# The last pair of tiles of an attention layer: an earlier closing block, parts in buffers of their own, and casts on two engines

**Trace summary.** How to read it: one execution, slowest core, us unless ns; L and a number is a source line. 1 busy time by engine, 2 the same in 40 slices (tenths; PEclk the granted TensorE clock), 3 DMA queues, 4 the chain that set the end, 5 groups by cost and what they waited for, 6 DMA issues and landing times. The chain is left out here.

```text
span 711.2 us, 12017 instructions
## 1 busy us (share of the span) xinstructions
PE 688.1 (97%) x3904; PEld 383.4 (54%) x3904; DVE 496.8 (70%) x1008; ACT 432.4 (61%) x665; POOL 149.4 (21%) x157
## 2 busy tenths in 40 slices
PE   4899999999999999999999999999999999999986
PEld 3666545555555555555555555555555555555543
DVE  7967655677776777677776766677776767677752
ACT  6766425755675667655675666656575676556571
POOL 1599980302002030302003030301103030300000
PEclk9999999999999999999999999999999999999998
DMA  8933984889999999999999999989999999998575
GB/s 313 349 107 72 216 196 121 216 209 221 229 214 228 221 228 213 223 221 204 233 223 218 207 222 231 240 213 227 223 216 203 224 216 231 215 223 147 128 148 133
DMA packets 298968, 147.92 MB, mean 208 GB/s; under 512 B 269504, under 2 KB 282560, under 8 KB 298944
## 3 DMA queue, kind: packets, MB, share of 16 engines
q1 hardware_dynamic: 298944, 147.62, 93.1%
HBM read 76.28 MB, written 4.19 MB: 113 GB/s over the span
## 5 line engine op out<-in xcount | busy, mean ns | idle before, releaser
L542 PE MATMUL ps_o<-v_hl,parts_t 128*128 128x512 f16 x1024 | 347.4, 380 | 6.0 <-DMA parts_t<-parts 6.0
L544 PE MATMUL ps_o<-v_hl,parts_t 128*128 128x256 f16 x1024 | 280.0, 273 | 0.0
L1012 DVE TENSOR_TENSOR parts<-prob,parts 128x1024 f16<-128x1024 f32 x128 | 163.1, 1274 | 128.0 <-ACT parts L785 128.0
L542 PEld LDWEIGHTS ps_o<-v_hl,parts_t 128*128 128x128 f16 x1024 | 100.5, 98 | 127.5 <-DMA parts_t<-parts 8.1
L775 ACT ACTIVATE prob<-prob,exp_bias,exp_scale 128x1024 f32<-128x1024 f32 x128 | 158.8, 1240 | 1.1
L785 ACT CAST parts<-prob 128x1024 f16<-128x1024 f32 x128 | 133.9, 1046 | 28.5 <-DMA parts_t<-parts 26.2
L819 ACT COPY ps_s<-ps_s 128x512 f32<-128x512 f32 x56 | 31.9, 570 | 174.4 <-DVE p_max L976 169.7
L976 DVE CUSTOM_DVE_ANT_0 prob<-ps_s,prob,p_max 128x512 f32<-128x512 f32 x154 | 114.9, 747 | 25.2 <-issue 18.8
L544 PEld LDWEIGHTS ps_o<-v_hl,parts_t 128*128 128x128 f16 x1024 | 100.5, 98 | 35.2
L377 POOL TENSOR_TENSOR gf<-gf 128x128 f32<-128x128 f32 x14 | 9.0, 645 | 443.2 <-ACT gf L793 443.2
L483 PE MATMUL ps_s<-ht_hi,ga 128*128 128x512 f16 x168 | 63.7, 379 | 0.3 <-DVE p_max L963 0.3
(11 more groups left out here) (126 smaller groups left out, 815.7 us busy)
## 6 DMA issues: line engine op xcount, KB each, us to landing
prob<-in_adj_dram SPq DMA_DIRECT2D x128, 512.0 KB, 4.7
x_out<-in_x_dram SPq DMA_DIRECT2D x32, 128.0 KB, 4.4
out_dram<-x_out SPq DMA_DIRECT2D x32, 128.0 KB, 4.1
prob<-in_x_dram SPq DMA_DIRECT2D x7, 512.0 KB, 8.2
parts_t<-parts SPq DMA_TRANSPOSE x128, 4.9
prob<-in_x_dram SPq DMA_DIRECT2D x2, 256.0 KB, 2.8
w_in<-in_L_gnn_W_Q_dram SPq DMA_DIRECT2D x1, 256.0 KB, 4.5
w_in<-in_L_gnn_W_K_dram SPq DMA_DIRECT2D x1, 256.0 KB, 5.0
```

The costliest lines, as they stand in the source:

```text
L542: nc.tensor.matmul(ps_o[:, j % 2, :], parts_t[:, q, 0, col, :], v_hl[:, m, :], start=(m == 0), stop=False)
L544: last = nc.tensor.matmul(ps_o[:, j % 2, 0:D], parts_t[:, q, 1, col, :], v_hl[:, m, 0:D], start=False, stop=(m == TILES - 1))
L1012: nc.vector.tensor_tensor(parts[:, q % 2, 1, :], prob[:, j % ABUFS, q * PAIR:(q + 1) * PAIR], parts[:, q % 2, 0, :], ALU.subtract).then_in ...
```

**Timings so far.**

| what | value |
|---|---|
| median of 3 runs | 714.79 us |
| profiled execution | 712.97 us, span 711.2 us |
| TensorE busy | 688.1 us, 97% of the span |
| VectorE busy | 496.8 us, 70% |
| ScalarE busy | 432.4 us, 61% |
| GpSimd busy | 149.4 us, 21% |
| low part, VectorE, 128x1024 (L1012) | 1274 ns, 128 times |
| exponential, ScalarE, 128x1024 (L775) | 1240 ns, 128 times |
| high part, ScalarE, 128x1024 (L785) | 1046 ns, 128 times |
| transpose, issue to landing (median) | 4.9 us, 128 times |

**Task.**

```python
h = relu(layernorm(x))                     # x: 4096 x 256, f32
scores = (h @ W_Q) @ (h @ W_K).T * adj / 16   # 4096 x 4096
out = x + softmax(scores, axis=1) @ (h @ W_V)
```

**Modification.** The last call of `turn` is written out on each engine with another order, and the closing loop is replaced. On TensorE, the products of the last pair have fewer blocks of weighing between them. On VectorE, the result of tile 28 moves behind the closing block, and the additions of block 2 stand together. Tile 29's last low part is made by GpSimd. Tiles 30 and 31 keep their parts and turned parts in the memory of `ht_hi`, `ht_lo`, `t_hi` and `t_lo`, which no product reads any more. Their first and third casts are made by VectorE. The last tile's product with the low part of the values goes to a bank of its own, so that its addition can be made ahead of the rest.

```diff
+        parts_own = (ht_hi.rearrange("p d n -> p (d n)").rearrange("p (q h m) -> p q h m", q=PAIRS, h=2), t_hi)
+        parts_t_own = (ht_lo.rearrange("p d n -> p (d n)").rearrange("p (q h b n) -> p q h b n", q=PAIRS, h=2, n=P),
+                       t_lo.rearrange("p q h (b n) -> p q h b n", n=P))
 # SyncE
+            def transpose_own(k, q):
+                sp.wait_ge(low_own, PAIRS * k + q + 1)
+                sp.dma_start_transpose(parts_t_own[k][:, q].rearrange("p h b n -> p (h b) n"),
+                                       parts_own[k][:, q].rearrange("p h m -> p (h m)")).then_inc(turned_own[k][q], 16)
-            tile(LOOPS + 1, 2, False)
-            tile(LOOPS + 1, 3, False)
-            store_tile(LOOPS + 1, 3)
+            tile(LOOPS, 4, False)
+            for q in range(PAIRS - 1):
+                transpose_pair(LOOPS, 5, q)
+                if q == 1:
+                    load_residual(LOOPS, 5)
...
+            transpose_own(0, 0)
+            transpose_own(0, 1)
+            store_tile(LOOPS, 4)
+            transpose_own(0, 2)
+            transpose_own(0, 3)
+            load_residual(LOOPS, 6)
+            transpose_own(1, 0)
+            store_tile(LOOPS, 5)
+            transpose_own(1, 1)
+            transpose_own(1, 2)
+            load_residual(LOOPS, 7)
+            transpose_own(1, 3)
+            store_tile(LOOPS, 6)
+            store_tile(LOOPS, 7)
 # GpSimd
+            pool.wait_ge(high_done, PAIRS * (TILES - 2))
+            nc.gpsimd.tensor_tensor(parts[:, q % 2, 1, :], prob[:, (TILES - 3) % ABUFS, q * PAIR:(q + 1) * PAIR],
+                                    parts[:, q % 2, 0, :], ALU.subtract).then_inc(low_pool, 1)
 # TensorE
-            for r in (6, 7):
-                weigh_values(LOOPS + 1, 1, r)
-            for j in (2, 3):
-                for r in range(CH):
-                    weigh_values(LOOPS + 1, j, r)
+            products_1_5(i, v, 3)
+            weigh_values(i, j, 6)
+            products_3_7(i, v, 2)
+            products_2_6(i, v, 3)
+            weigh_values(i, j, 7)
+            product_4(i, v, 2)
+            weigh_values(i, j + 1, 0)
+
+            products_3_7(i, v, 3)
+            weigh_values(i, j + 1, 1)
+            weigh_values(i, j + 1, 2)
+            product_4(i, v, 3)
+            for r in range(3, CH):
+                weigh_values(i, j + 1, r)
+            for q in range(PAIRS):
+                weigh_own(q)
+            for q in range(PAIRS):
+                weigh_last(q)
 # ScalarE
-            for q in (2, 3):
-                exp_pair(LOOPS + 1, 2, q)
-                high_parts(LOOPS + 1, 2, q)
-            bias_of(LOOPS + 1, 3)
-            for q in range(PAIRS):
-                exp_pair(LOOPS + 1, 3, q)
-                high_parts(LOOPS + 1, 3, q)
+            for k in range(2):
+                bias_of(LOOPS + 1, 2 + k)
+                exp_pair(LOOPS + 1, 2 + k, 0)
+                exp_pair(LOOPS + 1, 2 + k, 1)
+                high_own_parts(k, 1)
+                exp_pair(LOOPS + 1, 2 + k, 2)
+                exp_pair(LOOPS + 1, 2 + k, 3)
+                high_own_parts(k, 3)
 # VectorE
+            def split_own(k, q):
+                v = prob[:, 2 + k, q * PAIR:(q + 1) * PAIR]
+                if q % 2 == 0:
+                    dve.wait_ge(exp_done, PAIRS * (TILES - 2 + k) + q + 1)
+                    nc.vector.tensor_copy(parts_own[k][:, q, 0, :], v).then_inc(high_own, 1)
+                    dve.wait_ge(high_own, PAIRS // 2 * k + q // 2 + 1)
+                else:
+                    dve.wait_ge(high_done, PAIRS * (TILES - 2) + PAIRS // 2 * k + (q + 1) // 2)
+                nc.vector.tensor_tensor(parts_own[k][:, q, 1, :], v, parts_own[k][:, q, 0, :], ALU.subtract
+                                        ).then_inc(low_own, 1)
+            add_c12(i, v, 2)
+            add_c22(i, v, 2)
+            scale_c12(i, v, 2)
+            finish_c11(i, v, 3)
+            scale_c22(i, v, 2)
+            finish_c21(i, v, 2)
+            low_parts(i, j + 1, 2)
+
+            finish_c12(i, v, 3)
+            finish_c22(i, v, 3)
+            split_own(0, 0)
+            finish_c21(i, v, 3)
+            split_own(0, 1)
+            result(i, j)
+            split_own(0, 2)
+            split_own(0, 3)
+            result(i, j + 1)
+            for q in range(PAIRS):
+                split_own(1, q)
+            result(i, j + 2)
+            result(i, j + 3)
```

More of the change, by code:

```diff
@@ L200, in gnn_layer @@
         c22_scaled = sem("c22_scaled")
+        turned_own = [[sem(f"turned_own{k}_{q}") for q in range(PAIRS)] for k in range(2)]
+        high_own = sem("high_own")
+        low_own = sem("low_own")
+        low_pool = sem("low_pool")
+        weighed_low = sem("weighed_low")
         out_ready = sem("out_ready")
@@ L222, in main_turns @@
             body(LOOPS, 0, True)
-            body(LOOPS, 1, False)
         def block_count(i, n, b):
@@ L301, in turn @@
                 tile(i, 3 + 2 * v, more)
+            def transpose_own(k, q):
+                sp.wait_ge(low_own, PAIRS * k + q + 1)
+                sp.dma_start_transpose(parts_t_own[k][:, q].rearrange("p h b n -> p (h b) n"),
+                                       parts_own[k][:, q].rearrange("p h m -> p (h m)")).then_inc(turned_own[k][q], 16)
             main_turns(sp, turn)
-            tile(LOOPS + 1, 2, False)
-            tile(LOOPS + 1, 3, False)
-            store_tile(LOOPS + 1, 3)
+            tile(LOOPS, 4, False)
[3 more added lines that the diff above has]
+                    load_residual(LOOPS, 5)
+            q = PAIRS - 1
+            sp.wait_ge(low_pool, 1)
+            sp.wait_ge(weighed, PAIRS * (TILES - 4) + q + 1)
+            sp.dma_start_transpose(parts_t[:, q].rearrange("p h b n -> p (h b) n"),
+                                   parts[:, q % 2].rearrange("p h m -> p (h m)")).then_inc(turned[q], 16)
+            transpose_own(0, 0)
[12 more added lines that the diff above has]
+            store_tile(LOOPS, 7)
             sp.wait_ge(stored, 16 * TILES)
@@ L670, in turn, with weigh_own @@
                 weigh_values(i, j + 1, 5)
-            main_turns(pe, turn)
-            for r in (6, 7):
-                weigh_values(LOOPS + 1, 1, r)
-            for j in (2, 3):
-                for r in range(CH):
-                    weigh_values(LOOPS + 1, j, r)
+            def weigh_own(q):
+                pe.wait_ge(turned_own[0][q], 16)
+                if q == 0:
+                    pe.wait_ge(out_ready, TILES - 3)
+                for b in range(BPP):
+                    m = q * BPP + b
+                    nc.tensor.matmul(ps_o[:, 0, :], parts_t_own[0][:, q, 0, b, :], v_hl[:, m, :],
+                                     start=(m == 0), stop=False)
+                    last = nc.tensor.matmul(ps_o[:, 0, 0:D], parts_t_own[0][:, q, 1, b, :], v_hl[:, m, 0:D],
+                                            start=False, stop=(m == TILES - 1))
+                last.then_inc(weighed, 1)
@@ new lines, in weigh_last @@
+            def weigh_last(q):
+                pe.wait_ge(turned_own[1][q], 16)
+                if q == 0:
+                    pe.wait_ge(c11_scaled, (TILES - FIRST) // 2 * PAIRS)
+                    pe.wait_ge(out_ready, TILES - 2)
+                for b in range(BPP):
+                    m = q * BPP + b
+                    last = nc.tensor.matmul(bank_a[:, 0:D], parts_t_own[1][:, q, 0, b, :], v_hl[:, m, D:2 * D],
+                                            start=(m == 0), stop=(m == TILES - 1))
+                if q == PAIRS - 1:
+                    last.then_inc(weighed_low, 1)
+                for b in range(BPP):
+                    m = q * BPP + b
+                    nc.tensor.matmul(ps_o[:, 1, 0:D], parts_t_own[1][:, q, 0, b, :], v_hl[:, m, 0:D],
+                                     start=(m == 0), stop=False)
+                    last = nc.tensor.matmul(ps_o[:, 1, 0:D], parts_t_own[1][:, q, 1, b, :], v_hl[:, m, 0:D],
+                                            start=False, stop=(m == TILES - 1))
+                last.then_inc(weighed, 1)
@@ new lines, in _ @@
+            main_turns(pe, turn)
+            i, v, j = LOOPS, 1, 4
+            products_1_5(i, v, 1)
+            weigh_values(i, j - 1, 6)
+            products_3_7(i, v, 0)
+            weigh_values(i, j - 1, 7)
+            products_2_6(i, v, 1)
+            weigh_values(i, j, 0)
+            product_4(i, v, 0)
+            weigh_values(i, j, 1)
+            products_1_5(i, v, 2)
+            weigh_values(i, j, 2)
+            products_3_7(i, v, 1)
+            weigh_values(i, j, 3)
+            products_2_6(i, v, 2)
@@ new lines, in _ @@
+            weigh_values(i, j, 4)
+            product_4(i, v, 1)
+            weigh_values(i, j, 5)
+            products_1_5(i, v, 3)
[11 more added lines that the diff above has]
+                weigh_values(i, j + 1, r)
@@ L893, in turn, with high_own_parts @@
                 high_parts(i, j + 2, 1)
+            def high_own_parts(k, q):
```

(91 more changed lines are left out.)

**Forecast.** TensorE bounds the kernel (97% busy); 6.0 us of gaps, 1.7 us of clock, 0.5 us of small gaps and a 0.49 us addition were put at about 8.5 us at most, 7.5 us expected: 707.2 us, range 704.8 to 710.8.

**After the run.** The kernel now needs 1.3% less time.

The changed kernel took 703.77 us (median of 6 runs, 702.46 to 705.59) against 713.74 us for the kernel before in the same comparison (6 runs, 709.6 to 716.05): a ratio of 0.9873 with a 95% interval of 0.985 to 0.9895. It is faster, by 6 to 10 us.

What follows compares the result with a forecast made beforehand.

Steps and rivals of the forecast that it cites:

- The earlier row maximum: Last two tiles: row maxima come forward by about 3 us, as fewer blocks of weighing stand between the products.
- The casts: Last two tiles: half of the casts leave ScalarE; VectorE and ScalarE need some 7 us a tile, TensorE 10.4 us.
- The transposes: Last two tiles: 2.4 us each at 217 GB/s or 3.7 us at 142 GB/s, level with TensorE's 2.6 us.
- the allowance of 1 us for gaps: Last two tiles: small gaps of TensorE are left, so 7.5 us of the 8.5 us are expected.
- the 6.0 us of waits: TensorE's four gaps behind transposes: its end moves by 6.0 us if it never runs dry.
- The 0.5 us of small gaps: TensorE's end moves by a further 0.5 us of small gaps if it never runs dry.
- The way to the other side: Last two tiles: transposes crowd with stores and residual loads, 3.7 us each, clock at half, about 717 us; slower had chance 0.03.

**Why the prediction was right in its mechanism and too high in its time.**

**What bounds.** The prediction said that TensorE bounds the kernel and that only the last pair leaves it without work. That held. Before, TensorE stood idle three times for transposes after 655 us (2.43, 0.61 and 2.53 us) and then ran at half clock for 3.6 us; after, it waits once, for 0.31 us, and runs at full clock to the last product. This accounts for 5.6 + 1.8 us, and one closing addition moved ahead of the end for 0.5 us: 7.9 us. From the bias ahead of tile 29's exponentials to the end (the closing stretch), the traces show 57.45 us before, and 49.56 and 49.08 us in two traces of the changed kernel. The second is the better measure, as that bias came 0.5 us early in the first; so the change takes 8.4 us off the end, 0.5 us of them in no wait that the profile lists.

**The main cause** is that the last two tiles have buffers of their own for parts and turned parts. With only that added to the kernel before, the closing stretch was 4.6 us shorter (709.95 against 713.12 us in time). With only that taken from the changed kernel, the stretch was 4.4 us longer, ScalarE waited 10.2 us for transposes again, and TensorE idled for 2.3 us and lost its full clock for some 3.4 us. (Its time was 707.54 us, where the changed kernel took 703.77 and 705.98 us in two other comparisons; such medians don't settle the size.) In two shared buffers the steps close into a ring: a cast waits until the transpose two quarters back has read its buffer. One round of cast, low part and transpose took 1.05 + 1.24 + 3.65 = 5.9 us for two quarters in tile 30 of the kernel before, longer than the 5.2 us that TensorE needs to use them up. That gives a gap of 0.6 us. The round ahead of tile 31 took 7.9 us, as one transpose took 5.6 us to land, and the ring had left no lead to hide it: that is most of the gap of 2.53 us. With own buffers alone the same transpose took 5.2 us, and TensorE waited 0.4 us.

**The earlier row maximum** was forecast to come about 3 us sooner, and came 3.1 and 3.5 us sooner in the two traces. With the new order alone added to own buffers it came 2.1 us sooner, and the stretch shrank by a further 2.2 to 2.4 us, since the gap ahead of tile 30 closed. The low half on GpSimd and the bank of its own bring 1.0 us together, half of it the addition, and with the casts 1.4 us. So the parts are 4.6 + 2.4 + 1.4 = 8.4 us, as the whole.

**The casts.** The prediction listed half of the casts leaving ScalarE among what the change does, without a price. They are worth next to nothing: with all of them back on ScalarE and the rest as changed, the stretch from TensorE's last wait for ScalarE, of 0.31 us, to the end was 34.81 us, the same to the hundredth; with the low half and the bank also undone, they made 0.36 us. ScalarE was busy for 9.21 of 10 us with all casts, but a tile took it 9.6 us, which still fits under TensorE's 10.4 us.

**The transposes.** The question was whether transposes keep up, at 2.4 to 3.7 us each against 2.6 us of matmuls. The prediction expected them to run level with small gaps left, 1 us in all. No gap was left. From 680 to 690 us the DMA engines moved 230 GB/s. By the 0.52 MB that a transpose moves, that is 2.3 us for each. The rate of 142 GB/s read from 690 to 700 us of the kernel before was not a rate that transposes keep to: it holds the slow transpose, with 0 GB/s moved from 692 to 693 us, and a stretch from 696.1 to 698.0 us in which the queue waited for parts. The changed kernel had slow transposes too (5.6 and 5.7 us to landing, in tile 31), but they were ahead of TensorE by enough. So the allowance of 1 us for gaps was 0.9 us too much.

**The sum.** Its terms, 6.0 + 1.7 + 0.5 + 0.5 us, add up to 8.7 us and not to 8.5 us. Of the 6.0 us of waits, 0.46 us lay ahead of the part that the change touches, so 5.6 us could go. The 0.5 us of small gaps can't be found: the kernel before has one of 0.25 us there, the changed kernel one of 0.31 us.

**The base and the range.** Most of the miss is elsewhere. The forecast of 707.2 us subtracted 7.5 us from one median of 3 runs, 714.79 us, and its range began at 704.8 us. The measured 703.77 us is 3.4 us below the forecast. Of these, 1.0 us is the base, which was 713.74 us with three more runs, and 0.9 us the allowance for gaps. The remaining 1.6 us belong to no term: 713.74 - 8.4 is 705.3 us. In another comparison, with 712.27 us for the kernel before, the same sum, 712.27 - 8.4 = 703.9 us, missed the measured 705.98 us by 2.1 us the other way, so this is scatter between medians. The traces show scatter of that size in parts that the change doesn't touch: the bias of the third tile comes between 105.8 and 109.1 us, and TensorE waits between 0.3 and 4.6 us from 100 to 655 us. A range of 2.4 us below the forecast was narrower than that scatter and the drift of the base together. So what failed is the base of the sum together with this lower bound, and the term for gaps by 0.9 us, not the direction or the mechanism. That the second median fell into the range owes something to the same scatter.

**The way to the other side**, transposes of 3.7 us that leave gaps and keep the clock at half, did not come about; the mean clock was 1.00 throughout the tail.

What the half clock costs is the gap between starts. A product of 512 columns and one of 256 together took 0.64 us in the slow stretch and 0.325 us in the fast one, the two levels of 1.2 and 2.4 GHz. The Trainium skill, "TensorE: Matmul & The Clock Gate", section "Back-to-back issue gap", gives N / 1.2 ns cold and N / 2.4 + 2.5 ns warm for an isolated matmul; an estimate from that is 0.640 and 0.325 us for the 768 columns, and the trace agrees. For a stream of matmuls, each with its own weights, the same section gives about 131 ns at 512 columns. These matmuls stand in such a stream, and the next one started 0.22 us later at full clock, so here the first formula holds.

**What to carry to other kernels.**

At the end of a pipelined kernel, ask what memory has lost its last reader. A ring of buffers that never shows while the bottleneck has other work queued can set the pace once that work is gone; it also leaves no lead over a transfer that happens to be slow. Here the freed memory of the keys opened the ring for 4.4 to 4.6 us of 8.4, without moving a single operation. Then bring forward whatever the first of the closing steps waits for, and leave alone engines that merely look busy: the one that had 2 us less to do per tile bought 0 to 0.4 us. And when the expected gain is as small as the spread of a median, read it from a stretch between two marks in the trace, and give the time a range that covers what the untouched part varies by.

**What the runs showed of the hardware.**

- Gaps of like length treated the clock differently. In the kernel before, TensorE's gap of 2.5 us ahead of 695.7 us was followed by half clock from 696.9 us; the gap of 2.4 us ahead of 681.8 us was not. With shared buffers under the new order, a gap of 2.3 us was followed by half clock at once (0.52 from 693 to 695 us), and with own buffers alone one of 2.5 us was not. Which gap costs an extra 1.8 us can't be read from its length in these traces.
- One or two transposes of the last tile took 4.8 to 5.7 us from issue to landing in each of the eight traces, where that tile's others took 3.6 to 4.4 us, with the old order as with the new. TensorE had a gap of over 2 us ahead of that tile only where shared buffers kept the transposes from running ahead (2.53 and 2.31 us); with own buffers it had 0.4 us at most. Why they are slow stays open.
- The same cast from f32 to f16, 128x1024, took 0.69 us on VectorE and 1.05 us on ScalarE, while VectorE's subtraction of that size took 1.22 us. The Trainium skill, "VectorE: DVE Perf Modes", section "The perf-mode tier table (the rule you actually need)", has f32 copies in SBUF at a 2x mode and f32 `tensor_tensor` at 1x. Here the outputs and one operand of the subtraction are f16, and VectorE's two times stand as 1 to 1.8, which agrees.
- GpSimd took 2.13 us for the low half that takes VectorE 1.22 us; in this trace no wait of TensorE follows from it:

```profile
...
669.97 2.13 POOL L425 TENSOR_TENSOR parts<-prob,parts 128x1024 f16<-128x1024 f32 x1 [47.49 <-ACT parts L890]
```
